# First attention with its setup merged into one block, and a last attention whose key bias rides in the score products

**Profile.** How to read it: one execution, slowest core, us unless ns; L and a number is a source line. 1 busy time by engine, 2 the same in 40 slices (tenths; PEclk the granted TensorE clock), 3 DMA queues, 4 the chain that set the end, 5 groups by cost and what they waited for, 6 DMA issues and landing times. The chain is left out here.

```text
span 1455.8 us, 28890 instructions
## 1 busy us (share of the span) xinstructions
PE 1338.4 (92%) x11139; PEld 1000.9 (69%) x11139; DVE 1080.4 (74%) x2336; ACT 694.3 (48%) x1092; POOL 616.5 (42%) x804
## 2 busy tenths in 40 slices
PE   2999979999999889999999999999957669999999
PEld 1677757777666578888888788888835436565666
DVE  5788867777788658888888888887656278888842
ACT  0666643445433134444444444444425327777743
POOL 2455528533345424444444444444420035556431
PEclk9999979999999989999999999999978669999999
DMA  6343205331222300000010011100000000000001
GB/s 181 92 148 84 77 1 175 118 118 59 61 60 62 80 27 23 23 23 23 23 31 33 23 37 38 37 27 6 1 10 2 1 11 13 12 12 11 7 23 37
DMA packets 58842, 66.55 MB, mean 46 GB/s; under 512 B 8474, under 2 KB 46084, under 8 KB 58452
## 3 DMA queue, kind: packets, MB, share of 16 engines
q1 hardware_dynamic: 57440, 64.18, 14.7%
q10 hardware_dynamic: 1268, 0.53, 0.2%
HBM read 62.09 MB, written 2.49 MB: 44 GB/s over the span
## 5 line engine op out<-in xcount | busy, mean ns | idle before, releaser
L2235 POOL TENSOR_TENSOR l_exp<-l_exp,l_rec 128x1024 f32<-128x1024 f32 x64 | 121.4, 1898 | 315.4 <-DVE l_rec L2054 315.4
L1914 PE MATMUL J<-ctxT,w_wkv 128*128 128x128 f32 x1024 | 126.1, 283 | 2.7 <-DVE l_gbias L2030 2.7
L1914 PEld LDWEIGHTS J<-ctxT,w_wkv 128*128 128x128 f32 x1024 | 120.1, 196 | 6.7 <-issue 3.1
L1927 PE MATMUL J<-w_wkv,ctxT 128*128 128x512 f32 x256 | 120.6, 593 | 0.0
L2052 DVE TENSOR_REDUCE l_rec<-l_exp 128x8 f32<-128x1032 f32 x64 | 78.6, 1228 | 47.5 <-ACT l_exp L2182 47.5
L2038 DVE TENSOR_REDUCE l_top<-S 128x8 f32<-128x1024 f32 x64 | 78.0, 1219 | 27.4 <-PE S L1954 26.9
L2177 ACT COPY l_qT<-J 128x512 f32<-128x512 f32 x64 | 37.5, 586 | 114.3 <-PE J L1942 114.3
L2168 ACT ACTIVATE l_kT<-J,l_neg_nullk 128x512 f32<-128x512 f32 x64 | 43.6, 681 | 88.0 <-PE J L1914 87.9
L3100 ACT ACTIVATE l_exp<-l_exp 128x1024 f32<-128x1024 f32 x64 | 67.7, 1058 | 30.3 <-DVE l_exp L3023 30.3
L1974 PEld LDWEIGHTS O<-l_expT,l_vals 128*64 128x64 f32 x1024 | 55.3, 138 | 33.4 <-ACT l_expT L2186 29.7
L2044 DVE TENSOR_TENSOR l_exp<-S,l_top 128x1024 f32<-128x1024 f32 x64 | 77.9, 1218 | 0.1
(11 more groups left out here) (480 smaller groups left out, 3443.5 us busy)
## 6 DMA issues: line engine op xcount, KB each, us to landing
m_spread<-m_kept SPq DMA_DIRECT2D x32, 512.0 KB, 5.6
ctxT<-in_ctxT SPq DMA_DIRECT2D x64, 128.0 KB, 2.8
m_spread<-m_kept SPq DMA_DIRECT2D x32, 256.0 KB, 5.0
l_fold_w<-in_up_w SPq DMA_DIRECT2D x9, 512.0 KB, 4.0
l_fold_w<-in_down_w SPq DMA_DIRECT2D x9, 512.0 KB, 3.8
ctx<-in_ctx SPq DMA_DIRECT2D x8, 512.0 KB, 5.8
x<-in_x SPq DMA_DIRECT2D x4, 512.0 KB, 7.1
l_mask_bc<-in_mask_BxS_fk SPq DMA_DIRECT2D x4, 512.0 KB, 5.8
```

The lines of the kernel that those rows point to most:

```text
L1914: m = nc.tensor.matmul(K.J[:, i, t * P:(t + 1) * P], K.w["wkv2"][:, j, f:f + P], ctxT[:, b % 4, j, :], start=(j == 0), stop=(j == 1))
L1927: m = nc.tensor.matmul(K.J[:, 0, :], ctxT[:, b % 4, j, :], K.w["wkv2"][:, j, f:f + 512], start=(j == 0), stop=(j == 1))
L2235: nc.gpsimd.tensor_tensor(exp[:, s, :, 0:P], exp[:, s, :, 0:P], bc(rec[:, s, :].unsqueeze(2), [P, NT, P]), ALU.mult)\
```

**Old kernel.**

| | before |
|---|---|
| median of 3 runs | 1454.58 us |
| range | 1449.8 to 1455.72 us |
| the profiled execution | 1457.58 us, span 1455.8 us |
| mean granted TensorE clock | 0.959 |
| busy over the span | TensorE 92%, VectorE 74%, ScalarE 48%, GpSimd 42% |
| 0 to 20 us | TensorE 1.65 us, VectorE 12.40 us, 141 GB/s moved |
| 20 to 40 us | TensorE 10.80 us, VectorE 8.69 us, 225 GB/s moved |
| 60 to 80 us | TensorE 20.00 us, VectorE 16.31 us, 105 GB/s moved |

**Reference program.**

```python
# in layer 0
        src_trans = jnp.einsum('bsf,of->bso', src, W_src) + b_src
        tgt_trans = jnp.einsum('btf,of->bto', tgt, W_tgt) + b_tgt
        src_trans = src_trans * src_mask[:, :, None]
        tgt_trans = tgt_trans * tgt_mask[:, :, None]
...
        scores = jnp.einsum('bthd,bshd->bhts', q, k) / np.sqrt(HEAD_DIM)
        scores = jnp.where(src_mask[:, None, None, :] == 0, -jnp.inf, scores)
        attn = jax.nn.softmax(scores, axis=-1)
        tgt_update = jnp.einsum('bhts,bshd->bthd', attn, v).reshape(b, t, OUT_SIZE)
        cat_tgt = jnp.concatenate([tgt, tgt_update], axis=2)
        return jnp.einsum('btf,of->bto', cat_tgt, W_out) + b_out
# in layer 3
        k_mem, v_mem = jnp.split(memory, 2, axis=2)
        Q = _split_heads(query, NUM_HEADS) * dh ** (-0.5)
        Kh = _split_heads(k_mem, NUM_HEADS)
        Vh = _split_heads(v_mem, NUM_HEADS)
        logits = jnp.einsum('bhqd,bhkd->bhqk', Q, Kh) + b
        valid = (jnp.arange(S)[None, :] < seq_len[:, 0:1]).astype(jnp.float32)
        logits = logits + MASK_VALUE * (1.0 - valid)[:, None, None, :]
        weights = jax.nn.softmax(logits, axis=-1)
        out = jnp.einsum('bhqk,bhkd->bhqd', weights, Vh)
# the whole: each layer as this last one
    x = x + jnp.tanh(g_xattn[3]) * _L3_xattn_ref(ctx_2048, _layernorm(x, axis=-1), L3_xattn_b, itok_Bx1_68_817)
    x = x + jnp.tanh(g_ffn[3]) * _L3_ffn_ref(_layernorm(x, axis=-1), L3_ffn_W_exp, L3_ffn_b_exp, L3_ffn_up_weights, L3_ffn_up_bias, L3_ffn_down_weights, L3_ffn_W_con, L3_ffn_b_con, L3_ffn_down_bias)
```

**Modification.** The setup block goes. Its loads and its work move into the block of the first attention. x is loaded in parts of 4, 4, 8 and 16 sequences, the masks in the same parts, and the first four contexts between them; the statistics of the first eight sequences stand ahead of the loop, the others, four at a time, in its steps 0 to 5. The key bias is one float32 row in place of three bf16 parts, worked out in step 5; the patch ends are marked in steps 8 to 15 and counted in steps 6, 16 and 18. The product that adds the mask has one row in place of 64, and the clearing of its tile goes. In the last attention the keys, the queries and their normalised rows are laid out in groups of 32 rows with a gap behind each, and a 33rd row carries the bias on the side of the keys and ones on the side of the queries. So the score products have 33 rows, at partitions 0 and 64, and the bias products go, as do the 12 transfers of bias rows. Each sequence has four transfers of keys and bias, two turns of x in place of one, and two products on GpSimd to spread the keys in place of one.

```diff
+    ENDS_AT = (6, 16, 18)
+    PARTS = ((0, G4), (G4, 2 * G4), (2 * G4, 4 * G4), (4 * G4, NB))
+    part_of = lambda b: [b < end for _, end in PARTS].index(True)
...
+                load_x(0)
+                sp.dma_start(mask32[:, :], A["mask_BxS2_fk1"]).then_inc(small_loaded, 16)
+                load_context(0)
+                sp.dma_start(gates[:, 0:4], bc(A["g_xattn"].rearrange("(o g) -> o g", o=1), [P, 4])).then_inc(gates_loaded, 16)
+                sp.dma_start(gates[:, 4:8], bc(A["g_ffn"].rearrange("(o g) -> o g", o=1), [P, 4])).then_inc(gates_loaded, 16)
                 sp.dma_start(b_v[:, :], A["b_srcv"].rearrange("o p -> p o")).then_inc(b_v_loaded, 16)
-                load_context(0)
-                mv = A["mask_BxS2_fk1"].rearrange("(o b) k -> o b k", o=1)
-                for i in range(4):
-                    own = slice(8 * i, 8 * i + 8)
-                    sp.dma_start(mask_bc[:, own, :], bc(mv[:, own, :], [P, 8, P])).then_inc(mask_loaded[i], 16)
-                sp.wait_ge(cleared, 1)
+                load_mask(0)
+                load_x(1)
+                load_context(1)
+                sp.wait_ge(neg_ready, 1)
                 for e in range(2):
                     sp.dma_start(neg_rows[64 * e:64 * e + 1, :].rearrange("o (b k) -> o b k", b=NB), K.neg32[:, :]).then_inc(neg_moved, 16)
+                load_x(2)
+                load_mask(1)
+                load_context(2)
+                load_context(3)
+                load_x(3)
+                load_mask(2)
+                load_mask(3)
+                sp.dma_start(len32i[:, :], A["itok_Bx1_68_817"]).then_inc(lens_loaded, 16)
+                sp.dma_start(iota32[:, :], bc(A["c_iota"], [NB, P])).then_inc(lens_loaded, 16)
+                sp.dma_start(kb32[:, :], bc(A["L3_xattn_b"].rearrange("(o k) -> o k", o=1), [NB, P])).then_inc(lens_loaded, 16)
+                sp.dma_start(lens_i[:, :], A["lensT"]).then_inc(lens_loaded, 16)
+                sp.dma_start(upto[:, :], A["c_upto"]).then_inc(lens_loaded, 16)
+                sp.dma_start(iota_row[:, :], bc(A["c_iota"], [P, P])).then_inc(lens_loaded, 16)
...
                 for turn in range(TURNS4):
                     for b in range(4 * turn, 4 * turn + 4):
-                        if b > 0:
+                        if b > 3:
...
-                        own = slice(64 * e, 64 * e + 64)
-                        neg = bc(neg_rows[own, b * P:(b + 1) * P].unsqueeze(1), [64, HALF, P])
+                        own = slice(64 * e, 64 * e + 1)
+                        neg = bc(neg_rows[own, b * P:(b + 1) * P].unsqueeze(1), [1, HALF, P])
...
+                def count_ends(b, step):
+                    bank = K.O[:, (b + 1) % 2, :]
+                    pe.wait_ge(upd_copied, b - 2)
+                    if step == 0:
+                        pe.wait_ge(lens_ready, 1)
+                        nc.tensor.matmul(bank[:, 0:NB], upto[:, :], lens[:, :], start=True, stop=True).then_inc(counted, 1)
+                    elif step == 1:
+                        pe.wait_ge(ends_hot_ready, NB // G4)
+                        for i in range(NB):
+                            m = nc.tensor.matmul(bank[:, i:i + 1], ends_hot[:, i, :], K.ones_bf[:, 0:1], start=True, stop=True)
+                        m.then_inc(counted, 1)
+                    else:
+                        pe.wait_ge(ends_read, 2)
+                        nc.tensor.matmul(bank[:, 0:NB], upto[:, :], ends[:, :], start=True, stop=True).then_inc(counted, 1)
...
-                nc.vector.memset(neg_rows[:, :], 0.0).then_inc(cleared, 1)
-                ln_statistics(nc, K, v, ln_chain)
...
+                def first_statistics(first, end):
+                    v.wait_ge(x_loaded[part_of(first)], 16)
+                    for b in range(first, end):
+                        nc.vector.bn_stats(K.st6[:, b, :], K.x[:, b, :]).then_inc(parts_ready, 1)
+
+                def first_moments(n, first, end):
+                    own = slice(first, end)
+                    v.wait_ge(parts_ready, end)
+                    a, m2 = K.lna[:, own], K.lnb[:, own]
+                    nc.vector.tensor_tensor(K.mean[:, own], K.st6[:, own, 1], K.st6[:, own, 4], ALU.add).then_inc(ln_chain, 1)
+                    nc.vector.tensor_tensor(a, K.st6[:, own, 1], K.st6[:, own, 4], ALU.subtract).then_inc(ln_chain, 1)
+                    nc.vector.tensor_tensor(m2, K.st6[:, own, 2], K.st6[:, own, 5], ALU.add).then_inc(ln_chain, 1)
+                    v.wait_ge(ln_chain, 7 * n + 3)
+                    nc.vector.tensor_scalar(K.mean[:, own], K.mean[:, own], 0.5, None, ALU.mult).then_inc(ln_chain, 1)
+                    nc.vector.tensor_tensor(a, a, a, ALU.mult).then_inc(ln_chain, 1)
+                    nc.vector.tensor_scalar(m2, m2, 1.0 / D, EPS_LN, ALU.mult, ALU.add).then_inc(ln_chain, 1)
+                    v.wait_ge(ln_chain, 7 * n + 6)
+                    nc.vector.scalar_tensor_tensor(out=K.var[:, own], in0=a, scalar=0.25, in1=m2, op0=ALU.mult, op1=ALU.add)\
+                        .then_inc(ln_chain, 1)
+
+                def key_bias():
+                    v.wait_ge(lens_loaded, 96)
+                    nc.vector.tensor_copy(len32[:, :], len32i[:, :]).then_inc(bias_chain, 1)
+                    nc.vector.tensor_copy(lens[:, :], lens_i[:, :]).then_inc(lens_ready, 1)
+                    v.wait_ge(bias_chain, 1)
+                    nc.vector.tensor_scalar(past32[:, :], iota32[:, :], len32[:, 0:1], -1e12, ALU.is_ge, ALU.mult).then_inc(bias_chain, 1)
+                    v.wait_ge(bias_chain, 2)
+                    nc.vector.tensor_tensor(K.bias32[:, :], kb32[:, :], past32[:, :], ALU.add)
...
+                def mark_ends(t):
+                    own = slice(G4 * t, G4 * t + G4)
+                    v.wait_ge(ends_chain, 2)
+                    nc.vector.tensor_tensor(ends_hot[:, own, :], bc(iota_row[:, :].unsqueeze(1), [P, G4, P]),
+                                            bc(ends[:, own].unsqueeze(2), [P, G4, P]), ALU.is_equal).then_inc(ends_hot_ready, 1)
...
+                first_statistics(0, G4)
+                first_moments(0, 0, G4)
+                v.wait_ge(small_loaded, 16)
+                nc.vector.tensor_scalar(K.neg32[:, :], mask32[:, :], 0.0, -BIG, ALU.is_equal, ALU.mult).then_inc(neg_ready, 1)
                 v.wait_ge(K.w_loaded[0], K.w_count[0])
                 nc.vector.tensor_reduce(head4[:, :], K.w["head16"][:, :].rearrange("p (e l) -> p l e", e=2), AX.X, ALU.add)\
                     .then_inc(constants_set, 1)
                 v.wait_ge(b_v_loaded, 16)
                 nc.vector.tensor_scalar(b_v_all[:, :], K.ones_f[:, :], b_v[:, 0:1], None, ALU.mult).then_inc(constants_set, 1)
-                v.wait_ge(K.gates_ready, 1)
-                v.wait_ge(bias_summed, 1)
-                nc.vector.tensor_scalar(gate_bias[:, :], K.O[:, 0, 0:P], K.tg[:, 0:1], None, ALU.mult).then_inc(bias_ready, 1)
+                first_statistics(G4, 2 * G4)
+                first_moments(1, G4, 2 * G4)
...
+                    if b == ENDS_AT[0]:
+                        find_ends(b)
+                    if b == ENDS_AT[1]:
+                        clip_marks(b)
+                    if b == ENDS_AT[2]:
+                        plug_places(b)
...
+                    if b == 0:
+                        v.wait_ge(K.gates_ready, 1)
+                        v.wait_ge(bias_summed, 1)
+                        nc.vector.tensor_scalar(gate_bias[:, :], K.O[:, 0, 0:P], K.tg[:, 0:1], None, ALU.mult).then_inc(bias_ready, 1)
+                    if b < 6:
+                        first_statistics(2 * G4 + 4 * b, 2 * G4 + 4 * b + 4)
+                    if b == 1:
+                        first_moments(2, 2 * G4, 4 * G4)
+                    if b == 5:
+                        first_moments(3, 4 * G4, NB)
+                        key_bias()
+                    if 7 < b < 16:
+                        mark_ends(b - 8)
...
-                rstd(slice(0, G4))
+                rstd(0)
...
-                rstd(slice(G4, NB))
-                pool.wait_ge(bias_ready, 1)
...
+                    if b in (0, 2, 6):
+                        rstd((0, 2, 6).index(b) + 1)
...
-                for r in range(4):
-                    for i in range(3):
-                        row = 32 * r + i
-                        sp.dma_start(K.kbias_rows[row:row + 1, :].rearrange("o (b k) -> o b k", b=NB), K.part32[:, i, :])\
-                            .then_inc(K.kbias_moved, 16)
...
+                channels = A["ctxT"].rearrange("b (c h e i) t -> c e i b h t", h=2, e=2, i=32)
+                sp.wait_ge(rows_cleared, 1)
                 for b in range(NB):
                     need(sp, scores_ready, 2 * (b - 3))
-                    sp.dma_start(kT[:, b % 4, :], A["ctxT"].rearrange("b (c p) t -> p b c t", p=P)[:, b, 0, :])\
-                        .then_inc(keys_loaded[b % 4], 16)
...
-                pe.wait_ge(K.kbias_moved, 16 * 12)
+                pe.wait_ge(heads_scaled, 4)
...
```

(154 more changed lines are left out.)

9 lines of the change are left out of this document (4 added, 5 removed).

**After the run.** Change in run time: -1.3%.

The changed kernel takes 1435.31 us (median of 4 runs, 1431.99 to 1439.58) where the kernel before takes 1455.15 (4 runs, 1449.8 to 1455.93). The ratio is 0.9874, 95% interval 0.9849 to 0.9900: it is 1.3% faster, by 18 to 20 us, where 31.6 us were forecast. The profiled execution took 1431.99 us, with a span of 1430.2 against 1455.8 before.

A forecast was written before the change was run, and what follows sets the result against it. TensorE was taken to set the last attention's period, and the wait for the mask row the first score product. From 1454.6 us, 18 (start) and 13.5 (last attention) were subtracted, giving 1423 us, range 1412 to 1434.

The forecast's parts named there:

- the two ways in which time was to be saved: Whole kernel: an earlier start in the first block, net 18 us, and a shorter last attention, net 13.5 us.
- the earlier start: First attention: first score product at an estimated 13 us instead of 33.45, 20 us earlier.
- The 2 us that the loop of the first attention was to give back: First attention: 2 us taken back for statistics, end marks and counts sharing VectorE, and the fifth context wanted sooner.
- the 0.31 us that each half-sequence of the last attention was to save: Last attention: dropping bias products saves 0.31 us per half-sequence, 0.62 a sequence; one more turn adds about 0.13.
- the loads would hold up the fifth context: First attention: fifth context has the same 6 MB queued ahead but is wanted 20 us sooner; within the 2 us taken back.
- The late start: Last attention: first keys come about 2 us later, by the clearing, four transfers each and the doubled product.
- The rival: Last attention: 33-row operands do not overlap, four passes cost about 1.9 us, kernel about 1482 us; chance of slower 0.04.

**Why the prediction was right in its direction and wrong in its size.**

The forecast was 1423 us, 1412 to 1434, by 18 us from the first block and 13.5 from the last attention. Measured were 1435.31 us, just outside. The direction held, and so did the two ways in which time was to be saved. The main cause of the gain is the earlier start: with the merged first block alone the kernel took 1441.07 us against 1455.09 (ratio 0.9918, or 12 us by the ratio and 14 by the medians), and with the new last attention alone 1445.68 against 1452.73 (0.9946, or 7 to 8 us). Two steps of the forecast failed, and both are terms that were sized wrong. The 2 us that the loop of the first attention was to give back were 5.1 to 7.8 us, and the 0.31 us that each half-sequence of the last attention was to save were 0.21 us.

**The earlier start was nearly right.** The first score product was forecast at 13 us, 20 us earlier. It starts at 14.60 in place of 33.45, 18.85 us earlier. The forecast added some 8 us of loading and 4 us of statistics, square root and turn (its 1.5 MB at its 225 GB/s are 6.7 us, not 8). In the trace the statistics run while the weights are still on their way, the first product starts at 9.97 us, behind the weights, and the first scores come 4.63 us behind it, with all products in between at 1.2 GHz.

```profile
0.00:9.94 9.94, 0.00 (x0) 0.00 (x1) 3.02 (x20) 1.49 (x2) 2.80 (x7) 1.00 0.62 170
```

TensorE did nothing in that stretch, VectorE worked for 3.02 us, and 170 GB/s were moved. (The clock column says 1.00 ahead of the first change on record, at 27.0 us here; the 1.2 GHz are read from the score products, 2.08 us in place of 1.13.)

**What the loop gives back was mis-sized.** The forecast took 2 us for the statistics, marks and counts that now share the loop. The 31 steps from the first score product to the 32nd took 7.8 us more than before in the changed kernel's trace (167.00 against 159.18) and 5.1 us more with the merged block alone. The terms are these.

- The mask product, some 2.8 us, which the forecast passed over. It adds the mask to the scores; before it had 64 rows, as the score products ahead of it, and now it has one. It starts 1.06 us behind them in place of 0.96, and with its 64 rows put back a step fell from 5.19 to 5.09 us.
- Step 6, 6.60 us in place of 5.09. VectorE has its statistics, moments and key bias ahead of the maximum of the scores that the next step needs. In the timeline of the changed kernel:

```profile
48.31 1.13 PE L502 MATMUL S<-l_kz,l_qT 64*128 64x512 f32 x4
...
49.24 0.86 DVE L604 BATCH_NORM_STATS2 st<-x 128x6 f32<-128x128 f32 x4
...
51.48 0.28 DVE L628 TENSOR_TENSOR bias<-l_kb,l_past 32x128 f32<-32x128 f32 x1
...
51.69 1.21 DVE L680 TENSOR_REDUCE l_top<-S 128x8 f32<-128x1024 f32 x1
...
54.65 0.33 PE L538 MATMUL O<-w_ident,l_upd 128*128 128x128 f32 x1 [1.00 <-DVE l_upd L693]
...
54.91 1.13 PE L502 MATMUL S<-l_kz,l_qT 64*128 64x512 f32 x4
```

  The scores lay ready at 49.8 us, their maximum began at 51.69, TensorE waited 1.00 us, and the next scores came 6.60 us behind the last.
- The 32 small products that count the ends, 0.8 us in step 16.
- The clock. Step 1 took 7.31 us in this trace, for the most part at 1.2 GHz, and 4.7 in two traces of the same first block in which 2.4 GHz came earlier. These 2.6 us are most of the distance from 5.1 to 7.8. The code is the same on both sides, so they differ by the execution.

That the loads would hold up the fifth context was a worry without ground: among TensorE's waits in the loop there is none for a context.

**The saving a half-sequence was mis-sized, and this is the larger error of the last attention.** The forecast took the 0.31 us from the start of the bias products to that of the next group as the price of the bias products, so 0.62 a sequence, less 0.13 for one more turn. A sequence became 0.32 us shorter (6.29 to 5.97), not 0.49. Before, a half-sequence took 1.27 us from the start of its score products over the bias products to the next group, of 128 rows. Now it takes 1.06 us from the score products straight to that group, where the score products alone had taken 0.96 to the bias products. So a half-sequence saves 1.27 less 1.06, or 0.21 us, and a sequence 0.42 less the turn. Is it the 33rd row that keeps the 0.10 us? No: with score products of 32 rows, without the bias, the distance stayed 1.06 and the sequence 5.96. The passage to products of 128 rows is what is left, and it is the same 0.10 us that the mask product of one row cost in the first attention, where putting its rows back took it away. Over 32 sequences the error is about 5 us.

The Trainium skill, page TensorEngine Tiling (Array Packing), section Key Properties, says that changing the tiling mode, not merely the tile, drains TensorE. The trace agrees: 64 rows to 64 rows, and 32 rows to three, took 0.96 us, 64 rows to one row and 33 or 32 rows to 128 took 1.06. In the trace the weights of the next group are loaded ahead, while the scores stream, in the 0.96 us cases only; whether the drain or the late load makes the 0.10 us was not separated.

**The late start was nearly right, but its second cost was left out.** The first score product of the last block was forecast about 2 us later and came 1.65 later. In the changed kernel TensorE then stayed at 1.2 GHz longer: its mean clock in the first 30 us of the block was 0.55, against 0.67 in the kernel before. The last block became 6.2 us shorter. With the same last block behind the old first block the mean was 0.72 and the block 11.0 us shorter; with six idle products put into TensorE's wait it was 0.73 and the block 10.0 us shorter. So 4 to 5 us of the forecast's 13.5 hang on when the clock rises. What sets that moment was not settled: the waits of TensorE were the same in the fast and the slow case, 1.3 and 1.8 to 1.9 us.

**The rival was wrong.** It had the 33-row operands not run side by side and a time of 1482 us. The four passes of 512 columns took 1.13 us, just what those of 32 rows took; the two groups run side by side.

**What to carry to other kernels.**

When a small group of products is to be removed, do not price it by the distance from its start to the next group's. Look at the rows of the groups on both sides: if the removed one follows the one ahead of it without a loss, as the bias products of 3 rows did behind scores of 32, the passage to the next kind stays and only the stream of columns is saved (0.21 of 0.31 us here). For the same reason a product cut down to fewer rows can get slower, as the mask product did (a step of 5.19 us with one row, 5.09 with 64): put zeros in the rest and keep the neighbours' rows. And when work is moved into a loop that runs on one engine's rhythm, what counts is the slack of each single step and what the work stands in front of, not the mean slack of the stage: one step here took 6.60 us in place of 5.09.

**What the runs showed of the hardware.**

What followed the score products made a difference of 0.10 us at 2.4 GHz: 1.06 us for 64 to 1, 33 to 128 and 32 to 128 rows, in two attentions, in place of 0.96 us for 64 to 64 and 32 to 3 rows.

The same 128x512 product of ones in bf16 followed its like after 0.43 us at 1.2 GHz and after 0.22 us at 2.4 GHz.

A sum of two operands on VectorE, 32x128, took 0.28 us, and 1.13 us where a 128x512 product of GpSimd had started some 0.05 us ahead of it. It ended 0.14 us behind that product. One pair of rows shows this, and nothing here tests its cause.

Identical code took 273.0, 272.9 and 268.2 us for the last block, and 975.6 to 984.0 us between the two attentions, by how long TensorE was granted 1.2 GHz. Twenty idle products brought 2.4 GHz at once when real work followed without a gap (first score group 1.13 us in place of 2.08), and nineteen brought nothing for the work behind a wait of 2.29 us. The Trainium skill, page TensorE: Matmul & The Clock Gate, section HAM oscillation, tells of waits for transfers of 3 to 5 us that throttle the engine again, so that the work behind starts slow. The run with the idle products ahead of the weights agrees in kind, and with a shorter wait: the scores took 2.08 us behind the 2.29 us of waiting.
